# NF4 weights in chunks of 1408 columns, with nine comparisons on VectorE and six signs on ScalarE

### What is the reference?

```python
def nf4_quantize(w):                      # blocks of 64
    blocks = w.reshape(-1, 64)
    scalers_1 = jnp.max(jnp.abs(blocks), axis=1)
    scaler_mean = scalers_1.mean()
    sb = (scalers_1 - scaler_mean).reshape(-1, 64)
    qf = 256.0 / (2.0 * jnp.max(jnp.abs(sb), axis=1, keepdims=True))
    q_scalers = jnp.clip(jnp.round(sb * qf), -128, 127).astype(jnp.int8)
    scaled = blocks / scalers_1[:, None]
    idx = jnp.argmin(jnp.abs(scaled[..., None] - NF4), axis=-1)   # 16 values
    ...
def nf4_dequantize(...):
    deq = (q_scalers / qf[:, None]).astype(jnp.bfloat16) + scaler_mean
    return NF4[idx] * jnp.repeat(deq, 64)
w1, w2, w3 = map(nf4_roundtrip, (weight1, weight2, weight3))  # 1408x512, 1408x512, 512x1408
a = jnp.einsum('bsd,fd->bsf', x, w1)
b = jnp.einsum('bsd,fd->bsf', x, w2)
return jnp.einsum('bsf,df->bsd', jax.nn.silu(a) * b, w3)
```

### What was edited?

A chunk becomes 1408 columns: twelve chunks, unrolled, without register loops. VectorE does nine comparisons and ScalarE six signs for each, and TensorE takes a step's tile as soon as it is written. The second set of step tiles lies in the memory of the expert weights, which are loaded in the next block. VectorE does all ratios. From chunk 5 on it takes the sum from PSUM, adds the lowest value and scales in one instruction; for chunks 0 to 4 ScalarE copies the sum out and VectorE scales later. The mean of the scalers is a small product inside the product of chunk 4. Transposes of the first two matrices stand between the matmuls of chunks 8 to 11, as do the first four of the third, and the copies of them stand between the comparisons and ahead of signs. The first weight's load is cut in two, and the diagonals are made earlier. Of GpSimd's work on weights nothing but constants is left.

```diff
-    CHUNK = 704
-    PAIR = 2 * CHUNK
-    SEGS = [(0, 512), (512, 192)]
-    PAIRS = M * WIDE // PAIR
-    PER_M = WIDE // PAIR
-    PER = PAIR // NF4_BLOCK
+    CHUNK = 1408
+    CHUNKS = M * WIDE // CHUNK
+    PER_M = WIDE // CHUNK
+    PER = CHUNK // NF4_BLOCK
+    SEGS = [(0, 512), (512, 512), (1024, 384)]
     STEPS = len(NF4_LAST)
-    SIGNS = 2
+    SIGNS = 6
+    MORE = STEPS - SIGNS
+    UNSCALED = 5
...
+    DVE_COPIES = (1, 5, MORE - 1)
+    ACT_COPIES = (0, 2, 4)
+    TURNED = 24
+    TURNED_IN = {8: range(0, 4), 9: range(4, 10), 10: range(10, 16), 11: range(16, 20)}
...
-        step = [sb(f"w_step{i}", [P, STEPS, CHUNK], BF16) for i in range(2)]
+        step0 = sb("w_step0", [P, STEPS, CHUNK], BF16)
+        step = [step0[:, :, :], T["experts"][:, 0:STEPS * CHUNK].rearrange("p (j n) -> p j n", n=CHUNK)]
...
-        acc = [[ps(f"nf4_acc{i}_{j}", [P, BANK], F32) for j in range(2)] for i in range(2)]
-        mean_ps = ps("mean_ps", [P, BANK], F32)
-        tps = [ps(f"w_transposed{i}", [P, 2 * BANK], BF16) for i in range(2)]
-        late_tps = tps + [t[:, :].bitcast(BF16) for t in acc[0]]
-        loaded = [sem(f"w_loaded{m}") for m in range(M)]
+        acc = [ps(f"nf4_acc{i}", [P, 3 * BANK], F32) for i in range(2)]
+        turned_ps = [ps(f"w_turned{i}", [P, BANK], F32) for i in range(2)]
+        mean_ps = turned_ps[0]
+        tps = [t[:, :].bitcast(BF16) for t in turned_ps]
...
+            sp.dma_start(dst[:, 0:3, :], first[:, 0:3, :]).then_inc(loaded[0], 16)
+            sp.dma_start(dst[:, 3:11, :], first[:, 3:11, :]).then_inc(loaded[1], 16)
...
-            def ratios(i0, i1):
...
-            ratios(1, 3)
...
-            scaled(pool, LAST_TURN, LAST_CHUNKS, w_ready)
+            for b in range(2):
+                heads.rsqrt(pool, b, b)
+                heads.split(pool, b, b, 0)
...
+            def ratio(i):
+                dve.wait_ge(inv_ready, i + 1)
+                w = blocks(wn[:, columns(i)])
+                dve.tensor_tensor(w, w, spread(inv[:, parts(i)]), ALU.mult).then_inc(ratio_ready, 1)
+            def compare(i, turned=()):
+                dve.wait_ge(ratio_ready, i + 1)
+                if i >= 2:
+                    dve.wait_ge(acc_ready, i - 1)
+                for j in range(MORE):
+                    dve.tensor_scalar(step[i % 2][:, j, :], wn[:, columns(i)], NF4_LAST[j], None, ALU.is_gt).then_inc(steps_ready, 1)
+                    if j in DVE_COPIES and DVE_COPIES.index(j) < len(turned):
+                        copy_turned(dve, turned[DVE_COPIES.index(j)])
+            def scale_values(i):
+                dve.wait_ge(values_ready, i + 1)
+                w = blocks(wn[:, columns(i)])
+                dve.tensor_tensor(w, w, spread(scale[:, parts(i)]), ALU.mult).then_inc(scaled_ready, 1)
+            def scale_sums(i, pieces=((0, CHUNK),)):
+                dve.wait_ge(acc_ready, i + 1)
+                for a, n in pieces:
+                    f = scale[:, (i * CHUNK + a) // NF4_BLOCK:(i * CHUNK + a + n) // NF4_BLOCK]
+                    dve.scalar_tensor_tensor(out=blocks(wn[:, i * CHUNK + a:i * CHUNK + a + n]), in0=blocks(acc[i % 2][:, a:a + n]),
+                                             scalar=LOWEST, in1=spread(f), op0=ALU.add, op1=ALU.mult).then_inc(weights_ready, 1)
...
+                if i <= 3:
+                    largest(*((0, 1), (1, 4), (4, 8), (8, 12))[i])
...
+                if i == UNSCALED:
+                    requantize()
+                ratio(i)
+                compare(i, tuple(h for h in TURNED_IN.get(i - 1, ()) if h % 2 == 1))
+                if i > UNSCALED:
+                    if i == UNSCALED + 1:
+                        dve.wait_ge(scales_in, 16 * M)
+                    scale_sums(i - 1)
+                for k in range(*{6: (0, 2), 7: (2, 4), 8: (4, 5)}.get(i, (0, 0))):
+                    scale_values(k)
+                if i == 9:
+                    heads.ln_stats(dve, 2, 0, 1)
...
+            order_of = [j for n in range(3) for j in (3 * n, 3 * n + 1, MORE + 2 * n, 3 * n + 2, MORE + 2 * n + 1)]
+            def product(i):
+                if i >= 2:
+                    pe.wait_ge(*((values_ready, i - 1) if i - 2 < UNSCALED else (weights_ready, i - 1 - UNSCALED)))
+                turned = list(TURNED_IN.get(i, ()))
...
+                    if j < MORE:
+                        pe.wait_ge(steps_ready, i * MORE + j + 1)
+                    else:
+                        pe.wait_ge(signs_ready, i * SIGNS + j - MORE + 1)
+                    for a, w in SEGS:
+                        ins = pe.matmul(acc[i % 2][:, a:a + w], diag[:, j, :], step[i % 2][:, j, a:a + w],
+                                        start=(n == 0), stop=(n == STEPS - 1))
+                    if n % 2 == 1 and turned:
+                        transposes(turned.pop(0))
...
+            def sign(i, turned=()):
                 for j in range(SIGNS):
-                    ins = act.activation(step[k][:, STEPS - SIGNS + j, :], wn[:, bass.ds(i * PAIR + k * CHUNK, CHUNK)],
-                                         ACT.Sign, bias=turns[:, j:j + 1])
-                ins.then_inc(signs_ready, 1)
-                if not first:
-                    values(i - 1, k)
-            def signs(i, first=False):
-                for k in range(2):
-                    sign(i, k, first)
-            def values(i, k):
-                act.wait_ge(acc_ready, i * 2 + (k + 1))
-                for (a, w), ps_t in zip(SEGS, acc[k]):
-                    ins = act.activation(wn[:, bass.ds(i * PAIR + (k * CHUNK + a), w)], ps_t[:, 0:w], ACT.Copy, bias=LOWEST)
-                ins.then_inc(acc_used, 1)
+                    if j in ACT_COPIES and j // 2 < len(turned):
+                        copy_turned(act, turned[j // 2])
+                    if j == 0:
+                        act.wait_ge(ratio_ready, i + 1)
+                        if i >= 2:
+                            act.wait_ge(acc_ready, i - 1)
+                    act.activation(step[i % 2][:, MORE + j, :], wn[:, columns(i)], ACT.Sign,
+                                   bias=turns[:, j:j + 1]).then_inc(signs_ready, 1)
+            def values(i):
+                act.wait_ge(acc_ready, i + 1)
+                act.activation(wn[:, columns(i)], acc[i % 2][:, 0:CHUNK], ACT.Copy, bias=LOWEST).then_inc(values_ready, 1)
...
+            "experts": sb("experts", [P, 3 * 8192], BF16),
```

More of the change, by code:

```diff
@@ L137, in weights_block @@
         nth = sb("one_over_count", [SP_PARTS, 1], F32)
-        acc = [[ps(f"nf4_acc{i}_{j}", [P, BANK], F32) for j in range(2)] for i in range(2)]
-        mean_ps = ps("mean_ps", [P, BANK], F32)
-        tps = [ps(f"w_transposed{i}", [P, 2 * BANK], BF16) for i in range(2)]
-        late_tps = tps + [t[:, :].bitcast(BF16) for t in acc[0]]
-        loaded = [sem(f"w_loaded{m}") for m in range(M)]
+        acc = [ps(f"nf4_acc{i}", [P, 3 * BANK], F32) for i in range(2)]
+        turned_ps = [ps(f"w_turned{i}", [P, BANK], F32) for i in range(2)]
+        mean_ps = turned_ps[0]
+        tps = [t[:, :].bitcast(BF16) for t in turned_ps]
+        last_tps = [acc[0][:, BANK * k:BANK * (k + 1)].bitcast(BF16) for k in range(2)]
+        bank_of = lambda h: last_tps[h % 2] if h >= TURNED - 2 else tps[h % 2]
+        loaded = [sem(f"w_loaded{m}") for m in range(M + 1)]
         absmax_ready = sem("absmax_ready")
@@ L174, in load_weights @@
         def load_weights(sp):
-            for m, w in enumerate((dram["w1"], dram["w2"], dram["w3"])):
+            first = dram["w1"].rearrange("(t p) c -> p t c", p=P)
+            dst = wn[:, 0:WIDE].rearrange("p (t c) -> p t c", t=11)
+            sp.dma_start(dst[:, 0:3, :], first[:, 0:3, :]).then_inc(loaded[0], 16)
+            sp.dma_start(dst[:, 3:11, :], first[:, 3:11, :]).then_inc(loaded[1], 16)
+            for m, w in ((1, dram["w2"]), (2, dram["w3"])):
                 sp.dma_start(wn[:, m * WIDE:(m + 1) * WIDE].rearrange("p (t c) -> p t c", t=order(m)["t"]),
-                             w.rearrange("(t p) c -> p t c", p=P)).then_inc(loaded[m], 16)
+                             w.rearrange("(t p) c -> p t c", p=P)).then_inc(loaded[m + 1], 16)
         def scaler_trips(sp):
-            sp.wait_ge(absmax_ready, PAIRS)
+            sp.wait_ge(absmax_ready, CHUNKS)
             for m in range(M):
@@ L196, in scaler_trips, with copy_turned @@
                              dram["scales"][m].rearrange("(t p j) -> p t j", **o)).then_inc(scales_in, 16)
+        columns = lambda i: slice(i * CHUNK, (i + 1) * CHUNK)
+        parts = lambda i: slice(i * PER, (i + 1) * PER)
         blocks = lambda ap: ap.rearrange("p (b k) -> p b k", k=NF4_BLOCK)
[L200 to L210, removed]
+        spread = lambda ap: ap.unsqueeze(2).to_broadcast([P, ap.shape[1], NF4_BLOCK])
+        def copy_turned(eng, h):
             m, b, half = h // 8, h // 2 % 4, h % 2
@@ L220, in copy_half @@
                 src = src.rearrange("p (t c) -> p t c", c=P)
-            if h < 8 or half == 0:
```

(179 more changed lines are left out.)

70 lines of the change are left out of this document (7 added, 63 removed).

### Where does the old version spend its time?

The page is one execution under the profiler, slowest core; times in us unless marked ns, Lnnn a source line. Parts: engine busy times, 40 slices in busy tenths (PEclk is TensorE's granted clock), DMA queues, the critical chain, the costliest instruction groups (busy, mean ns, idle before and its releaser), DMA issues.

```text
span 1249.9 us, 20471 instructions
## 1 busy us (share of the span) xinstructions
PE 1086.8 (87%) x7734; PEld 470.4 (38%) x7734; DVE 949.0 (76%) x1422; ACT 573.9 (46%) x1054; POOL 485.5 (39%) x673
## 2 busy tenths in 40 slices
PE   4668685999999999877989999999999999977798
PEld 2334361222222222223444433444444444434343
DVE  7998968999999998643679648787487874658565
ACT  2333252888888888672234232443313432123321
POOL 4843432776786657111535320144111441003200
PEclk9888895999999999798999999999999999997599
DMA  5100205554656468417000060101501010010000
GB/s 173 42 0 9 51 1 160 119 172 138 179 151 174 138 167 186 120 36 156 1 20 18 35 103 1 53 10 44 101 1 43 18 44 1 1 42 10 1 1 34
DMA packets 80643, 85.98 MB, mean 69 GB/s; under 512 B 15382, under 2 KB 60710, under 8 KB 80550
## 3 DMA queue, kind: packets, MB, share of 16 engines
q1 hardware_dynamic: 63382, 57.99, 17.0%
q0 software_dynamic: 17168, 26.75, 8.9%
HBM read 65.17 MB, written 25.70 MB: 73 GB/s over the span
## 4 chain that ended last, share of the span: by engine, by line
PE 39%; DVE 10%; issue 2%; ACT 2%; POOL 1%; DMA 1%; SPq 0%; DVEq 0%; POOLq 0%; ACTq 0%
PE bank L1483 8%; PE bank L1508 6%; PE bank L1593 5%; PE bank L1662 4%; PE bank L1667 4%; PE bank L1609 3%; DVE masked L1250 2%; PE bank L1519 2%; PE bank L1534 2%; PE bank L1613 1%; DVE den L1262 1%; DVE probs_t L1268 1%; PE bank L1547 1%; DVE z_t_lo L1392 1%; DMA zeros<-mix_dram 1%
## 5 line engine op out<-in xcount | busy, mean ns | idle before, releaser
L760 DVE TENSOR_REDUCE maxima<-score_ps 128x2 f32<-128x1024 f32 x256 | 299.1, 1222 | 38.1 <-PE score_ps L793 37.6
L858 ACT ACTIVATE exp<-score_t_ps 128x512 f32<-128x512 f32 x512 | 278.5, 598 | 54.6 <-PE score_t_ps L811 43.9
L826 PE MATMUL mix_ps<-exp,v_t 128*32 128x256 f32 x2048 | 174.7, 414 | 11.2 <-ACT mixed L872 11.0
L388 PE MATMUL nf_acc<-w_step,w_diag 128*128 128x512 bf16 (+1 forms) x720 | 124.8, 337 | 52.9 <-DVE w_step L324 50.5
L1172 POOL TENSOR_TENSOR masked<-masked,max 128x512 f32<-128x512 f32 x64 | 66.6, 1040 | 211.5 <-DVE max L1257 211.5
L324 DVE TENSOR_SCALAR w_step<-w_natural 128x704 bf16<-128x704 bf16 x312 | 121.9, 465 | 8.6 <-PE nf_acc L388 7.6
L793 PE MATMUL score_ps<-k_stack,q_stack 48*128 48x512 f16 x512 | 104.4, 404 | 20.5 <-DMA k_stack<-pieces_dram 13.4
L1764 ACT ACTIVATE silu<-bank 128x512 f32<-128x512 f32 x72 | 43.0, 597 | 159.3 <-PE bank L1662 154.7
L388 PEld LDWEIGHTS nf_acc<-w_step,w_diag 128*128 128x128 bf16 x720 | 67.9, 103 | 108.9 <-issue 64.7
L811 PE MATMUL score_t_ps<-q_stack,k_stack 49*128 49x512 f16 x512 | 102.5, 396 | 3.1 <-ACT exp L858 0.9
L826 PEld LDWEIGHTS mix_ps<-exp,v_t 128*32 128x32 f32 x2048 | 56.9, 149 | 111.6 <-issue 53.1
(11 more groups left out here) (202 smaller groups left out, 1933.0 us busy)
## 6 DMA issues: line engine op xcount, KB each, us to landing
mix_dram<-mixed SPq DMA_DIRECT2D x32, 256.0 KB, 2.3
pieces_dram<-tile_rows POOLq DMA_DIRECT2D x28, 256.0 KB, 2.9
q_stack<-pieces_dram SPq DMA_DIRECT2D x64, 96.0 KB, 2.3
k_stack<-pieces_dram SPq DMA_DIRECT2D x64, 96.0 KB, 2.4
e_w<-in_e_w POOLq DMA_DIRECT2D x24, 256.0 KB, 6.2
w_natural<-in_w SPq DMA_DIRECT2D x3, 1408.0 KB, 10.1
v_t<-in_ctx_v SPq DMA_DIRECT2D x16, 256.0 KB, 4.5
v_ctx<-in_ctx SPq DMA_DIRECT2D x4, 1024.0 KB, 5.2
```

Of the source, the lines that this page charges most:

```text
L388: ins = pe.matmul(ps_t[:, 0:w], diag[:, j, :], step[k][:, j, a:a + w], start=(j == 0), stop=(j == STEPS - 1))
L760: dve.tensor_reduce(both, sps[s % 2][:, :, :], AX, ALU.max).then_inc(s_used, 1)
L826: ins = pe.matmul(mix_ps[32 * j:32 * j + 2 * R, cols], vt[b % 2][:, t, :, 4 * (g % 2) + j], ex[2 * t + j % 2][:, j // 2, cols], start=(r = ...
L858: act.activation(ex[s][:, a, :], stp[u % BANKS][:, :], ACT.Exp, scale=0.25).then_inc(st_used, 1)
```

### How long did it take before?

| what | value |
|---|---|
| three runs | 1251.62, 1255.58, 1257.66 us |
| profiled execution, its span | 1251.78 us, 1249.9 us |
| TensorE busy over the span | 1086.8 us (87%) |
| VectorE busy | 949.0 us (76%) |
| ScalarE busy | 573.9 us (46%) |
| GpSimd busy | 485.5 us (39%) |
| mean granted TensorE clock | 0.94 |
| VectorE busy, 40 to 60 us and 60 to 80 us | 19.93 us in each |
| TensorE busy, 40 to 60 us and 60 to 80 us | 11.44 us at clock 0.83, 10.71 us at 0.76 |

### What happened to the run time?

The edit saved 3.8% of the run time.

The changed kernel takes 1206.57 us, median of 4 runs (1205.05 to 1213.44), against 1256.53 us for the kernel before, median of 4 (1251.62 to 1257.66): a ratio of 0.962, 95% interval 0.958 to 0.966. The time lies 0.6 us inside the low end of the predicted range.

A forecast was written before the change was run, and what follows sets the result against it. VectorE was taken to bound the weights stage: about 138 us of work behind a first 9 us, plus a 7 us tail, ends it at 154 us instead of 190; 36 us saved gives 1220 us, between 1206 and 1236.

The forecast's parts named there:

- a stage as long as its busiest engine's work: Weights stage: three engines loaded almost alike, VectorE's work sets the length; last copy at about 154 us instead of 190.
- VectorE's sum: Weights stage: comparisons 55 us, ratios and scalings 39, maxima and reciprocals 22, other work 12, GpSimd's disturbance 10; about 138 us.
- a lost overlap of comparisons and signs: Weights stage, a way to end slower: comparisons and signs no longer overlap, about 1290 us in all; chance of slower 0.03.
- Products at half clock: TensorE in the weights stage, the slower case: 18.6 us a chunk, 223 us in all, the time about 1290 us.
- TensorE's sum: Weights stage: twelve products of 9.3 us take 111 us, transposes add 9; about 120 us, more at low clock.
- VectorE sets the pace: Weights stage: VectorE is busy nearly without a gap and bounds the stage, up to the last copy at about 190 us.
- GpSimd's stalls: VectorE's comparisons slow beside GpSimd: 26 take 6.64 us undisturbed, 7 take 9.38 beside it; three remaining splits cost perhaps 10.
- Ratios and scalings: VectorE in the weights stage: twelve ratios and twelve scalings at about 1.63 us each add 39 us.
- six signs: ScalarE in the weights stage: six signs of 1408 columns cost 8 to 10 us a chunk, at most 120 us in all.
- The tail: End of the weights stage: the last chunk's sums, transposes and copies add some 7 us.
- The transposes: TensorE in the weights stage: at 0.78 us for 11, they add 9 us to its products' 111 us.
- the next stage move forward unchanged: Stage behind the barrier, first scores at 195.25 us before: it starts 36 us earlier and is otherwise unchanged.

### Why was the prediction right in sum and wrong in its main step?

**The outcome and its main cause.** The change gains 50 us, 42 of them in the weights stage, the preparation of the three weights up to its last copy. The kernel before was held by VectorE, for whose comparisons TensorE waited 50.5 us (14.4 of them at its start), but unloading VectorE was not enough. Six signs on ScalarE and all weight products on VectorE, put into the kernel before together, give 1251.76 us: the engines then wait for each other in a ring, TensorE for ScalarE's copies of the sums (33.4 us), VectorE for TensorE (31.1 us) and ScalarE for VectorE's ratios (19.3 us). The main cause of the gain is that the new form opens this ring: TensorE takes each step's tile as it is written, and VectorE reads the finished sum straight from PSUM. With nothing but TensorE's waits put back to whole chunks, the changed kernel takes 1239.74 us in place of 1206.57: 29.0 of the stage's 42.3 us are gone. With ScalarE copying all sums instead, each copy behind six signs, it takes 1238.04 us. In the kernel before with both loads moved, handing over each step singly, with ScalarE's copy ahead of its signs and the loops unrolled, brings 1223.56 us in place of 1251.76.

The lighter load is a condition too: the changed kernel with two signs a chunk again takes 1220.94 us, and with the ratios back on GpSimd 1220.49 us. The single losses (33, 31, 14 and 14 us, and 7 us for the transposes put behind the last product) add up to twice the whole gain: each is a condition of the same overlap, and they can't be booked one by one.

**The step that failed: a stage as long as its busiest engine's work.** The prediction added up each engine's durations and took VectorE's sum, 138 us behind the first 9 us, as the pace. It named a lost overlap of comparisons and signs only as a way to end slower, and gave the hand-over between the engines no price. Products at half clock, which it feared in that case, did not come: the granted clock in the changed kernel's stage was 0.97. In the kernel before such a sum misleads: four comparisons a chunk moved to ScalarE, alone, took 3.7 us off the stage, where 24 us of VectorE's work went (24 chunks, four comparisons of 0.255 us). TensorE's waits for VectorE halved there, to 25.5 us, but it waited 17.4 us for the first chunk's signs and 11.2 us for ScalarE's copies, so it stood still ahead of its products for 54 us against 53; beside GpSimd the remaining comparisons still lost some 40 us. In the changed kernel TensorE's sum holds (122.5 us busy, 120 forecast), and only the hand-over lets the stage follow it.

**VectorE sets the pace: true before, after only for the first 50 us.** In the changed kernel TensorE waited 5.19 and 3.81 us for comparisons up to 49.66 us. From there it ran with about 6 us of gaps to the end of the stage, at 9.08 us a chunk. VectorE had slack; ScalarE, busy for 58.3 of the 60 us from 70 to 130 us, had hardly any.

**GpSimd's stalls: right, smaller than they look.** Comparisons of the kernel before lost 42 us: 121.9 us measured for 312 of them, against 0.255 us each undisturbed (26 in 6.64 us). But VectorE must then do the products itself, 39.7 us in the changed kernel against 11.6 before. With the products moved to VectorE alone, the kernel before ended its stage 10.7 us earlier, at 1243.61 us in all. With the ratios alone put back on GpSimd, the changed kernel took 1220.49 us, and nine comparisons took 20.04 us beside GpSimd instead of 4.00: the median one 2.86 us, as long as a product of GpSimd (2.77 us). The Trainium skill, SBUF — State Buffer, section SBUF: two separate sides, says that VectorE's two-port fast modes and GpSimd share a pair of ports under an exclusive lock, held for a whole instruction, so that the later one blocks. By that rule a comparison waits out an instruction of GpSimd; these times agree, and the maxima on VectorE stayed at 1.6 us in all the runs.

**The terms.** Ratios and scalings came to 39.7 us together (39 forecast), a product to 9.08 us (9.3), six signs to 8.27 us (8 to 10). VectorE's sum was 13 us too large, 124.8 us busy against 138: nine comparisons take 4.01 us undisturbed, so twelve chunks 48 us instead of 55, and GpSimd disturbed them by some 6 us instead of 10. The tail was too large as well: 7 us were set for the last sums, transposes and copies, and the last copy ended 2.8 us after the last product. So the stage ended at 147 us, not 154. That the end lies so near the forecast is luck in part: it was set by TensorE's first start at 9.71 us, behind GpSimd's making of the diagonals, its 122.5 us of work and 15 us of waits, not by VectorE's sum.

**The transposes** were counted as TensorE's work wherever they stand, and that held: with all of them put behind the last product the stage ends only 2.6 us later.

**Open.** The prediction had the next stage move forward unchanged. It did within some 4 us; the part of the 50 us that the two profiles don't place (their spans differ by 38 us) was not traced. The kernel before with both loads moved and the steps handed over singly ends its stage at 160.68 us; what the last 13.3 us to 147.36 owe to the long chunks, to the sums read from PSUM and to the transposes inside the products was not tried apart.

### What carries over to other kernels?

Before adding up loads, follow one round of a pipeline through the engines in their program order: what stands behind what on an in-order engine, and what waits for it on the next. If the round goes through three engines with whole tiles handed over, moving work from the busiest engine can gain nothing, or lose. Hand over in the smallest pieces the consumer can start on, let the consumer read the result where it lies, and only then balance the loads.

### What did the runs show of the hardware?

A scaling with an addition out of PSUM cost VectorE no more than a product in SBUF: 1.62 us for 128 x 1408 in both. The Trainium skill, VectorE: DVE Perf Modes, section Rules for kernel authors, has elementwise work on a matmul's output either accept the slowest mode or copy to SBUF first if many operations follow; with one operation the rows bear out reading in place, and a copy on ScalarE first, behind its six signs, made the kernel 31 us slower, by the ring it closed.

TensorE's clock made the longer waits dearer. A product took 9.08 us when it followed another, and 11.96 us after 5.88 us of idle time. Stretches of the run in which TensorE waited for whole chunks (us, busy us of PE, PEld, DVE, ACT and POOL, then the granted clock):

```profile
105.00:111.00 6.00, 0.29 (x2) 0.00 (x0) 6.00 (x8) 6.00 (x5) 0.00 (x0) 0.94 0.00 0
111.00:117.00 6.00, 5.84 (x16) 2.27 (x17) 5.91 (x11) 4.09 (x4) 0.00 (x0) 0.50 0.01 3
117.00:123.00 6.00, 5.95 (x31) 2.99 (x31) 0.00 (x0) 4.20 (x4) 0.00 (x0) 1.00 0.00 0
```

After the idle stretch the clock stood at its lower level, 0.50 or 1.2 GHz, through the next, in which 16 matmuls ran; in the one after that 31 ran at the full 2.4 GHz. Not every wait did this: in the changed kernel TensorE waited 3.43 us just before 105.02 us, and the granted clock was 1.00 from 98 to 105 us and from 105 to 111 us.
